# Fused projection columns laid out as queries, keys and values by element, with two value elements per turn, split first loads and identity turns in TensorE's waits

**Profiler page.** How to read it: one execution, slowest core, us unless ns; L and a number is a source line. 1 busy time by engine, 2 the same in 40 slices (tenths; PEclk the granted TensorE clock), 3 DMA queues, 4 the chain that set the end, 5 groups by cost and what they waited for, 6 DMA issues and landing times.

```text
span 564.3 us, 19367 instructions
## 1 busy us (share of the span) xinstructions
PE 482.4 (85%) x8358; PEld 365.8 (65%) x8358; DVE 466.1 (83%) x818; ACT 332.3 (59%) x605; POOL 249.8 (44%) x249
## 2 busy tenths in 40 slices
PE   3456889999999999999999999999999796844897
PEld 2234576767776777776767677777777574633675
DVE  7757689898989898989898989898989896724797
ACT  0024375858585858585858585858585958542121
POOL 0014465646465555555555555555555554300000
PEclk9668899999999999999999999999999999856799
DMA  8210101010101010110011010111000000000154
GB/s 255 79 57 5 55 12 49 16 45 11 50 21 40 13 47 21 40 28 33 20 42 26 35 26 34 29 34 29 3 12 3 3 2 2 2 2 1 59 198 190
DMA packets 11829, 23.00 MB, mean 41 GB/s; under 512 B 2144, under 2 KB 5856, under 8 KB 11744
## 3 DMA queue, kind: packets, MB, share of 16 engines
q1 hardware_dynamic: 11744, 21.77, 11.9%
HBM read 13.37 MB, written 6.29 MB: 35 GB/s over the span
## 4 chain that ended last, share of the span: by engine, by line
PE 64%; ACT 16%; issue 11%; DVE 7%; POOL 1%; DMA 0%; SPq 0%; POOLq 0%; ACTq 0%; DVEq 0%
PE psA L421 15%; PE psPC L369 9%; PE psO L384 8%; PE psA L396 7%; PE psPC L462 7%; ACT vT L584 5%; PE psS L357 4%; ACT PT L567 3%; ACT OT L595 2%; PE psS L1135 2%; ACT Pr L573 2%; PE psPC L450 2%; ACT kp L553 2%; PE psPC L1135 2%; PE psA L407 2%
## 5 line engine op out<-in xcount | busy, mean ns | idle before, releaser
L657 POOL TENSOR_TENSOR Pr<-Sm,mx 128x768 f32<-128x768 f32 x64 | 94.4, 1476 | 193.8 <-DVE mx L776 193.8
L421 PE MATMUL psA<-wq,hT 128*128 128x384 f16 x576 | 111.1, 332 | 2.7 <-DVE hT L790 2.7
L567 ACT ACTIVATE PT<-psPC 128x384 f32<-128x384 f32 x128 | 62.9, 492 | 61.2 <-PE psPC L369 60.5
L369 PE MATMUL psPC<-ident,Pr 128*128 128x128 f32 x512 | 82.6, 285 | 8.7 <-ACT Pr L573 5.0
L421 PEld LDWEIGHTS psA<-wq,hT 128*128 128x128 f16 x576 | 54.5, 99 | 37.5 <-DVE hT L790 3.3
L573 ACT ACTIVATE Pr<-Pr 128x768 f32<-128x768 f32 x64 | 53.9, 842 | 33.1 <-POOL Pr L657 33.0
L369 PEld LDWEIGHTS psPC<-ident,Pr 128*128 128x128 f32 x512 | 56.5, 142 | 23.6 <-ACT Pr L573 11.7
L772 DVE SCALAR_TENSOR_TENSOR Sm<-psS,small,mask 128x768 f32<-128x768 f32 x64 | 64.8, 1012 | 7.6 <-PE psS L357 4.9
L384 PEld LDWEIGHTS psO<-PT,vT 128*49 128x49 f32 x2048 | 54.7, 127 | 20.0 <-issue 10.6
L384 PE MATMUL psO<-PT,vT 128*49 128x48 f32 x2048 | 65.0, 214 | 0.9 <-ACT PT L567 0.8
L396 PE MATMUL psA<-XNT 128*128 128x256 f32 x192 | 51.3, 422 | 14.8 <-DVE small L991 7.5
(11 more groups left out here) (105 smaller groups left out, 752.7 us busy)
## 6 DMA issues: line engine op xcount, KB each, us to landing
XNT<-x_patches SPq DMA_DIRECT2D x16, 384.0 KB, 3.9
out<-H SPq DMA_DIRECT2D x16, 384.0 KB, 2.3
H<-txt_whole SPq DMA_DIRECT2D x16, 240.0 KB
H<-emb SPq DMA_DIRECT2D x32, 40.0 KB
XNT<-tok_w SPq DMA_DIRECT2D x1, 768.0 KB, 5.4
O<-w_qkv SPq DMA_DIRECT2D x1, 768.0 KB, 7.7
H<-emb SPq DMA_DIRECT2D x16, 48.0 KB
bq_sb<-b_qkv SPq DMA_DIRECT2D x1, 384.0 KB, 7.8
```

The costliest lines, as they stand in the source:

```text
L369: mm = nc.tensor.transpose(psP[:, k, :], Pr[un // 2 % 2][:, 8 * (un % 2) + 2 * k:8 * (un % 2) + 2 * k + 2, :].rearrange("p a b -> p (a b)" ...
L421: mm = nc.tensor.matmul(A_bank(par, 3 + 2 * r + ch)[:, 0:384], hT16[:, hw, k, r * P:(r + 1) * P], wq16[:, ww, k, ch * 384:(ch + 1) * 384], ...
L567: nc.scalar.activation(PT[un % 2][:].rearrange("p k (v s) -> p k v s", v=2), psP.rearrange("p k (v s) -> p k v s", v=2)[:, :, :, 0:S], ACT ...
L657: nc.gpsimd.tensor_tensor(dst, src, top, ALU.subtract).then_inc(s_sub, 1)
```

**Timings so far.**

| what | before |
|---|---|
| median of 3 runs | 566.33 us (565.64 to 566.56) |
| profiled execution | 566.17 us, span 564.3 us |
| TensorE busy | 482.4 us (85%) |
| VectorE busy | 466.1 us (83%) |
| ScalarE busy | 332.3 us (59%) |
| GpSimd busy | 249.8 us (44%) |
| granted TensorE clock, whole span | 0.946 |
| chain that ended last | PE 64%, ACT 16%, issue 11%, DVE 7% |

**Reference program.**

```python
h = tok(x, W, b, pos_emb)                      # 128 images -> 16 tokens of 256
h = concatenate([h, txt], axis=1)              # 48 tokens each (16 + 32)
n = _layernorm(h)
x = n @ W_qkv + b_qkv
x = x.reshape(Bv, HEADS, Sv, -1)               # 16 heads by a plain reshape of (48, 768)
q, k, v = jnp.split(x, 3, axis=-1)             # 48 values of a head and token: 16 q, 16 k, 16 v
attn = softmax(q @ k.T * (2 * 256) ** -0.5 + causal_mask)
h = h + (attn @ v).reshape(Bv, Sv, -1) @ W_out + b_out
n = _layernorm(h)                              # then a ternary-weight layer
xn = (n - mean(n)) * rsqrt(var(n) + 1e-3) * gamma_ln + beta_ln
beta = mean(abs(weight)); w_q = clip(round(weight / (beta + EPS)), -1, 1)
gamma = max(abs(xn))                           # over the whole batch
xq = clip(xn * QB / gamma, -QB + EPS, QB - EPS)
h = h + (xq @ w_q) * (gamma * beta / QB)
```

**Change tried.** The host now orders the columns of the fused weights and bias as 256 query, 256 key and 256 value columns, the values by element and then by head. A row group's projection is one group of 512 columns (queries and keys) and one of 256 (values). VectorE writes queries and keys to `qk`, values to `vE`, padded to 64 rows an element, so that one transpose turns two elements: 8 transposes a step in two groups, where there were 16 in four. The order of the parts is changed on every engine. `pe_keep(n)` adds n transposes of the identity, whose results nobody reads, at seven places of the head and the tail. The first weights and the first images come in halves, four loads move to ScalarE's queue, and the work on the weights' scales is put in another order.

```diff
+COLUMNS = (slice(0, 2 * E), slice(2 * E, 3 * E))
...
-        qkv = sb("qkv", [P, R, QKV])
+        qk = sb("qk", [P, R, 2 * E])
+        vE = sb("vE", [P, D, SP2])
...
-        ONES = 20
+        ONES = 21
...
+        def pe_keep(n):
+
+            for _ in range(n):
+                nc.tensor.transpose(psP[:, 0, :], ident[:], ident[:])
...
             if emb:
                 pe_embed(pe, s + 2, par, 0)
                 pe_embed(pe, s + 2, par, 1)
-            if cur:
-                pe_scores(pe, s, par, 0, prev)
             if s >= 2:
                 pe_turn_norm(pe, s - 2, 0)
+            if cur:
+                pe_scores(pe, s, par, 0, prev)
             if prev:
                 pe_turn(pe, s - 1, 1 - par, 7)
             if nxt:
                 pe_norm(pe, s + 1, 1 - par, 0, emb)
-                pe_norm(pe, s + 1, 1 - par, 1, emb)
-            if prev:
-                pe_values(pe, s - 1, 1 - par, 6)
-                pe_values(pe, s - 1, 1 - par, 7)
-            if cur:
-                pe_scores(pe, s, par, 1, prev)
-            if s >= 2:
-                pe_turn_norm(pe, s - 2, 1)
-            if nxt:
-                pe_project(pe, s + 1, 1 - par, 0, 0)
-            if cur:
-                pe_turn(pe, s, par, 0)
-            if nxt:
-                pe_project(pe, s + 1, 1 - par, 0, 1)
-            if cur:
-                pe_values(pe, s, par, 0)
-                pe_turn(pe, s, par, 1)
             if s == 0:
                 pe.wait_ge(s_abs, 1)
                 pe_rows(pe, "mean")
+            if nxt:
+                pe_norm(pe, s + 1, 1 - par, 1, emb)
+            if prev:
+                pe_values(pe, s - 1, 1 - par, 6)
+                pe_values(pe, s - 1, 1 - par, 7)
+            if s >= 2:
+                pe_turn_norm(pe, s - 2, 1)
+            if cur:
+                pe_scores(pe, s, par, 1, prev)
+            if nxt:
+                pe_project(pe, s + 1, 1 - par, 0, 0)
+            if cur:
+                pe_turn(pe, s, par, 0)
+            if nxt:
+                pe_project(pe, s + 1, 1 - par, 0, 1)
+            if cur:
+                pe_turn(pe, s, par, 1)
+            if nxt:
+                pe_project(pe, s + 1, 1 - par, 1, 0)
+            if s == ST:
+                pe_keep(40)
             if prev:
                 pe_turn_outputs(pe, s - 1, 0)
-            if nxt:
-                pe_project(pe, s + 1, 1 - par, 1, 0)
+            if cur:
+                pe_scores(pe, s, par, 2, prev)
             if prev:
                 pe_turn_outputs(pe, s - 1, 1)
             if cur:
-                pe_scores(pe, s, par, 2, prev)
+                pe_values(pe, s, par, 0)
             if nxt:
                 pe_project(pe, s + 1, 1 - par, 1, 1)
             if prev:
                 pe_project_out(pe, s - 1, 0)
+            if cur:
+                pe_turn(pe, s, par, 2)
             if nxt:
                 pe_project(pe, s + 1, 1 - par, 2, 0)
             if cur:
-                pe_turn(pe, s, par, 2)
-                pe_values(pe, s, par, 1)
+                pe_scores(pe, s, par, 3, prev)
+            if nxt:
+                pe_project(pe, s + 1, 1 - par, 2, 1)
+            if cur:
                 pe_turn(pe, s, par, 3)
-            if prev:
-                pe_project_out(pe, s - 1, 1)
-            if nxt:
-                pe_project(pe, s + 1, 1 - par, 2, 1)
-            if cur:
-                pe_values(pe, s, par, 2)
-                pe_values(pe, s, par, 3)
-                pe_scores(pe, s, par, 3, prev)
-                pe_turn(pe, s, par, 4)
             if s == 0:
                 pe_columns(pe, "mean")
+            if cur:
+                pe_values(pe, s, par, 1)
+                pe_values(pe, s, par, 2)
             if nxt:
                 pe_turn_values(pe, s + 1, 1 - par, 0)
+            if prev:
+                pe_project_out(pe, s - 1, 1)
+            if cur:
+                pe_turn(pe, s, par, 4)
+                pe_values(pe, s, par, 3)
+            if nxt:
+                pe_turn_values(pe, s + 1, 1 - par, 1)
             if cur:
                 pe_turn(pe, s, par, 5)
-            if nxt:
-                pe_turn_values(pe, s + 1, 1 - par, 1)
-            if cur:
                 pe_values(pe, s, par, 4)
                 pe_values(pe, s, par, 5)
                 pe_turn(pe, s, par, 6)
...
+            pe.wait_ge(wq_max, 1)
+            pe_rows(pe, "weights")
+            pe_columns(pe, "weights")
+            pe_keep(8)
             pe_embed(pe, 1, 1, 0)
             pe_embed(pe, 1, 1, 1)
-            pe.wait_ge(wq_max, 2)
-            pe_rows(pe, "weights")
-            pe_columns(pe, "weights")
+            pe_keep(8)
...
+            pe_keep(40)
...
+            cols = COLUMNS[ch]
             for i, (hw, ww) in enumerate(((0, 0), (1, 0), (0, 1))):
                 for k in range(KT):
-                    mm = nc.tensor.matmul(A_bank(par, 3 + 2 * r + ch)[:, 0:384], hT16[:, hw, k, r * P:(r + 1) * P],
-                                          wq16[:, ww, k, ch * 384:(ch + 1) * 384], start=(i == 0 and k == 0),
-                                          stop=(i == 2 and k == KT - 1))
+                    mm = nc.tensor.matmul(A_bank(par, 3 + 2 * r + ch)[:, 0:cols.stop - cols.start],
+                                          hT16[:, hw, k, r * P:(r + 1) * P], wq16[:, ww, k, cols],
+                                          start=(i == 0 and k == 0), stop=(i == 2 and k == KT - 1))
             mm.then_inc(q_mm, 1)
...
         def pe_turn_values(pe, s, par, part):
 
             if part == 0:
                 pe.wait_ge(q_ev, after(s, 6, 6))
-            rows = qkv[:].rearrange("p r (j c) -> p (r j) c", c=S)
-            for q in range(2 * part, 2 * part + 2):
-                A_free(pe, s, 9 + q)
-                for i in range(4):
-                    mm = nc.tensor.transpose(A_bank(par, 9 + q)[0:S, i * P:(i + 1) * P], rows[:, :, 2 * D + 4 * q + i],
-                                             ident[:])
-                mm.then_inc(v_mm, 1)
+            A_free(pe, s, 9 + part)
+            for i in range(4):
+                e = 8 * part + 2 * i
+                mm = nc.tensor.transpose(A_bank(par, 9 + part)[:, i * P:(i + 1) * P],
+                                         vE[:, e:e + 2, :].rearrange("p e s -> p (e s)"), ident[:])
+            mm.then_inc(v_mm, 1)
...
-            act.wait_ge(q_ev, after(s, 6, 2 * r + 2))
+            act.wait_ge(q_ev, after(s, 6, 2 * r + 1))
...
-            for q in range(2 * part, 2 * part + 2):
-                act.wait_ge(v_mm, after(s, 4, q + 1))
-                src = A_bank(par, 9 + q)[0:S, :].rearrange("p (e v u w) -> p u v w e", e=4, v=2, u=2)
+            act.wait_ge(v_mm, after(s, 2, part + 1))
+            for x in range(2):
+                src = A_bank(par, 9 + part)[64 * x:64 * x + S, :].rearrange("p (e v u w) -> p u v w e", e=4, v=2, u=2)
                 for hu in range(2):
-                    dst = vT[par][64 * hu:64 * hu + S, :, 32 * hu + 4 * q:32 * hu + 4 * q + 4].rearrange("p (v w) e -> p v w e", v=2)
-                    a = nc.scalar.activation(dst, src[:, hu], ACT.Copy)
-                a.then_inc(v_ev, 1)
...
+            if nxt:
+                pool_bias(pool, s + 1)
...
+        def dve_biases(dve):
+
+            for g in range(3):
+                nc.vector.tensor_scalar(bq_parts[:, g, :], bq_parts[:, g, :], wq_scale[:, g:g + 1], None,
+                                        ALU.mult).then_inc(wq_sc, 1)
+            dve.wait_ge(s_one, ONES)
+            for b in range(2):
+                for hu in range(2):
+                    ones = vT[b][64 * hu:64 * hu + 64, :, 32 * hu + D]
+                    nc.vector.tensor_scalar(ones, ones, wq_scale[64 * hu:64 * hu + 64, 2:3], None, ALU.mult).then_inc(wq_sc, 1)
+            dve.wait_ge(wq_sc, 11)
+            dve.wait_ge(s_const, 3)
...
-            nc.vector.tensor_tensor(qkv[:, r, ch * 384:(ch + 1) * 384], A_bank(par, 3 + 2 * r + ch)[:, 0:384],
-                                    bq_sb[:, ch * 384:(ch + 1) * 384], ALU.add).then_inc(q_ev, 1)
+            cols = COLUMNS[ch]
+            out, bank, bias = qk[:, r, :], A_bank(par, 3 + 2 * r + ch)[:, 0:cols.stop - cols.start], bq_sb[:, cols]
+            if ch == 1:
+                out = vE[:, :, r * J:(r + 1) * J]
+                bank, bias = (x.rearrange("p (e j) -> p e j", e=D) for x in (bank, bias))
...
+                act.wait_ge(x_half, 16)
+                nc.scalar.dma_start(wq_in.rearrange("p (k n) -> p k n", k=KT),
+                                    w_qkv.rearrange("(k p) n -> p k n", p=P)).then_inc(w_q, 16)
+                nc.scalar.dma_start(bq_sb[:], b_qkv.partition_broadcast(P)).then_inc(w_bq, 16)
...
+                place_e(act, 0, 0, (1,))
+                nc.scalar.dma_start(wo_sb[:], w_out.rearrange("(k p) n -> p k n", p=P)).then_inc(w_o, 16)
+                nc.scalar.dma_start(bo_sb[:], b_out.partition_broadcast(P)).then_inc(w_o, 16)
...
```

(89 more changed lines are left out.)

97 lines of the change are left out of this document (44 added, 53 removed).

**Estimate beforehand.** The prediction took TensorE to bound the steps (busy 25.35 of 26.80 us), with VectorE the next limit. From 566.3 us it took 22 for the steps, 3 for the head and 2 for the tail: 539 us, range 528 to 554.

**Outcome.** Faster: a run takes 5.2% less time than it did.

The changed kernel took 536.23 us (median of 4 runs, 533.98 to 539.9) where the kernel before took 566.16 us: a ratio of 0.948, with a 95% interval of 0.942 to 0.953. The forecast was 539 us.

A forecast was written before the change was run, and what follows sets the result against it.

The forecast's parts named there:

- 22 us from the steps: Repeated steps: 1.4 us less a step, to about 25.4 us, over 15 to 16 steps gives 22 us.
- 3 from the head: Head: earlier embedding, shorter chain of scales and later bias scaling give some 4 us, less about 1 for clearing the padded tile.
- 2 from the tail: Tail: some 3 us back in the last layer, but identity turns may cost something before the last outputs; 2 us in all.
- eight transposes fewer (1.2 us): Steps: eight value transposes instead of sixteen take about 1.04 us, so 1.2 us a step go.
- their waits for a bank (1.2 us): Steps: the third and fourth value groups' waits of 0.98 and 0.22 us for ScalarE to empty the bank disappear.
- a step of 26.80 us less 1.4 us: Steps: the step of 26.80 us, with TensorE busy 25.35, shortens by 1.4 us to about 25.4 us.
- The cut of 2.4 to 1.4 us: Steps: 2.4 us on offer, but VectorE at 23.81 us becomes the next limit, 94% busy, so only 1.4 us counted.
- the last layer: Tail: its first group took 5.46 us where a later one takes 2.59; with the clock held up some 3 us return.
- the forty turns before the last outputs: Tail: forty identity turns in TensorE's queue may cost as much as the faster projections behind them return.
- The way to the other side: Steps: new orders idle VectorE a further 3 us, step 27.3 us, time about 572 us; chance of slower 0.04.

**Why the prediction was right in sum, and where its parts were not.**

The time, 536.2 us against a forecast of 539, and the sign were right. The parts were 22 us from the steps, 3 from the head and 2 from the tail; the traces of before and after show 21.7 us from the steps (20.0 and 1.7), a head that is 2.2 us longer, and 6.8 us from the tail. That is 26.3 us; the profiled execution of the changed kernel is 3.7 us slower than the median one, and no trace shows where those lie.

**The main cause** is the combination of the new column layout with the new order of the parts, which took the repeated step from 28.16 to 26.76 us. Neither works alone. With the layout and the old orders (and the new head and tail) the kernel took 570.8 us; with TensorE's gap filled by identity transposes, so that its clock stayed up, it took 565.2 us and a step 28.13 us. With the orders on the old layout, head and tail it took 591.1 us and a step 30.72 us. The traces show the link. With four value groups, the next embedding uses the bank of the third group, whose copy the new order of ScalarE puts last: TensorE waited 2.09 us a step for it. With two groups it uses the bank of the first one and waits for nothing: the embedding begins at 212.37 us, the last value copies at 213.55 us. So the last copies can be put off, and the copies of attention weights that TensorE needs next can go first. Queries and keys in one 512-column group let ScalarE start after one eviction; in the run of the orders on the old layout it waited 10.4 us in four steps for the second. That the combination is needed is shown; which part of the layout (two elements a transpose, or 512 and 256 columns) and which engine's order bring how much is not, since no run separates them.

**The steps' mechanism failed: the forecast let eight transposes fewer (1.2 us) and their waits for a bank (1.2 us) carry the gain.** Both went, and in the old orders that gave 0.03 us a step, because TensorE then waited 1.6 us at the attention values, whose copy stood behind four value copies in ScalarE's queue. And the work itself was worth less than its length: with each value transpose issued twice, under the new orders, a step took 27.18 us, 0.42 us more for 0.9 us more of transposes. I had treated the new orders as a risk only; 0.98 of the 1.40 us a step are there with all sixteen transposes issued.

**The size, a step of 26.80 us less 1.4 us, was right, its base was wrong.** 26.80 us was the length of the window that I had looked at, not the distance between two embeddings, which is 28.16 us. The step became 26.76 us. The cut of 2.4 to 1.4 us was meant for VectorE, the next limit; VectorE is now busy 93% of the step, close to the 94% that I gave, but that was computed from a step too short on both sides, with work too small (23.8 us, where whole steps have 25.2 us before and 24.9 us after). The gain from the steps came out at its size by luck, since the two terms that it was cut from gave 0.03 us a step under the old orders, and the orders had no term.

**The head, forecast to give 3 us, gave none in the profiled execution.** The first normalised rows were indeed begun sooner (29.25 us against 32.02 us), but the scaling of the biases, put behind them, took 3.5 us in VectorE's queue where it had taken 2.0 us (the last section shows the one operation that was drawn out), and both the eviction of the second embedding, for which TensorE waited, and the low halves of the rows (what rounding to 16 bits leaves over, also an input of the projection) stood behind it; the projections began at 36.0 us, as before (35.9 us). Behind that the granted clock decides: from 36 to 56 us it was 0.84 before, 0.68 in the changed kernel's trace and 1.00 in that of the run with doubled value transposes, whose first subtraction came at 54.7 us instead of 59.1 us. The 36 projection matmuls took 9.20 us in the changed kernel and 6.63 us in that run, the embedding behind them 4.77 and 2.83 us: together 4.5 us, all of the 4.4 us between the two. The value groups held this embedding up as they did before: it waited 3.5 us for their copies. Moving the eviction ahead of the scaling alone changed nothing that can be measured (534.7 us). Why the clock of the head differs between kernels whose heads are almost the same isn't settled; by the four mean clocks of the changed kernel, its spread of 534 to 540 us may come from there. If all of the 3.7 us between the profiled and the median execution did, the median head would be 1.5 us shorter than before, an estimate that still misses the 3 us.

**The tail, forecast to give 2 us, gave 6.8 us: a term mis-sized.** The identity turns hold the clock through the tail: without them the kernel took 544.0 us, 7.7 us more by the medians; the traces show 3.6 us of it between the last subtraction and the first clip and 2.5 us in the last layer. I had the last layer right (3 us, measured 2.8; its first group took 2.84 us where it had taken 5.46 us), but charged the forty turns before the last outputs with what they bring. They took 4.53 us at full clock and were done as the outputs arrived, and the projections behind them took 2.0 instead of 3.8 us; 3.1 us were gained by the time of the last residual addition.

**The way to the other side** (new orders idling VectorE by a further 3 us a step) did not happen, but it was no idle fear: the same orders on the old layout lengthened the step by 2.56 us, and VectorE idled 5.8 us a step where it had idled 3.0. Its own numbers didn't fit together: a step of 27.3 us instead of 26.8, less 5 us in head and tail, gives about 569 us and not 572.

**What to carry to other kernels.**

A wait that a change removes is worth only what the next wait in the same engine's queue leaves of it; before counting it, look for what the next instruction needs and where that stands in the order of the engine that makes it. A ring of shared banks ties layout and order together: the number of its tenants decides whose copy the next stage waits for, so the two should be changed and timed together, since each alone can be a loss. Where TensorE has to wait anyway, work nobody reads can pay, if it ends when the real work arrives; measure a step from one instruction to its next occurrence, not by a window that looks about as long.

**What the runs showed of the hardware.**

TensorE's clock fell inside a steady pipeline, not only in head and tail. In the new layout with the old orders TensorE was busy 3.90 of the 6.10 us before a slow embedding, its longest single gap there being 1.60 us, and then ran at a mean granted clock of 0.62 (of 2.4 GHz, so mostly at the 1.2 GHz level) for an embedding, 4.44 instead of 2.76 us. That came in nearly every second step; before an embedding at full clock TensorE was busy 3.92 of 6.10 us, after a gap of 1.57 us, so that the gap alone doesn't tell which step will be slow. Ten identity transposes in the gap ended it altogether. With the new orders on the old layout, after a wait of 2.09 us, the embedding ran at 0.64 in each of the steps looked at.

A VectorE operation can be held until a GpSimd one ends. Three scalings of the biases, 128x256 each, took 347 to 348 ns in the kernel before, where no GpSimd operation ran beside them. In the changed kernel the second of them took 1905 ns, beside a GpSimd addition of 1.85 us over 128x768:

```profile
30.22 2.43 DVE L794 TENSOR_SCALAR bq_sb<-bq_sb,small 128x256 f32<-128x256 f32 x3
...
30.38 1.85 POOL L686 TENSOR_TENSOR H<-H,bo_sb 128x768 f32<-128x768 f32 x1 [1.17 <-DVE z L822]
```

The Trainium skill, "SBUF — State Buffer", section "Who interferes with whom", says that the two engines share one pair of ports, that whoever issues first holds it for the whole instruction while the other is blocked, and that VectorE's tensor_scalar can be among the operations that ask for it. The trace agrees with that rule: the slow operation began 0.10 us behind the GpSimd one, at 30.48 us, and is drawn out until just behind its end, to 32.39 us against 30.38 + 1.85 = 32.23 us.

The same was seen in the steps, where it depends on a tenth of a microsecond. In the new layout with the old orders a VectorE operation of only 128x3 began 0.06 us behind GpSimd's maximum subtraction in each of 14 steps, took 1.43 us and ended 0.02 us behind it; in the kernel before it began 0.13 to 0.16 us ahead of the subtraction and took 0.16 us.

```profile
244.53 1.43 DVE L853 SCALAR_TENSOR_TENSOR small<-mv,small 128x3 f32<-128x3 f32 x1 [0.25 <-POOL small L711]
```

In the two steps of that run from 220 to 276 us this operation isn't on the chain that ended last, which goes through ScalarE's value copies. What the 1.3 us cost the step isn't tested.
